# Two graph layers on one core: block 0's masks in the other half of the picks buffer, counts before features, and new orders

## The diff under test

Block 0's masks are written into the half of `picked` that block 1 will use, so all eight chunks have a place of their own; the sync engine loads block 1's columns one by one behind the picks that free them. The sync engine also issues the weights, which ScalarE issued before, and loads rows and features in another order. ScalarE does all of block 0's masks before any features. Block 0's sums go to `pa[:, 0:2]` (banks 4 and 5 of `ps`), and block 1's first sum no longer waits for `hid_low(0)`. Block 1's pads and reach are turned ahead of block 0's last sum. The orders of VectorE and ScalarE change in every block, and TensorE's turns in blocks 2 and 3.

```diff
@@ -205,9 +205,9 @@
         rden = carve([E], F32, 4)
 
         ps = ctx.enter_context(nc.psum_tensor("ps", [P, 8, BLK], F32))
-        agg = ps[:, 0:2, :]
         far = ps[:, 2:4, :]
         pa = ps[:, 4:8, :]
+        agg = [pa[:, 0:2, :]] + [ps[:, 0:2, :]] * (NB - 1)
...
@@ -260,30 +260,38 @@
 
                 sp.dma_start(picked[:, b % 2, c * E:(c + 1) * E, :], adj_cols[b, c]).then_inc(cols_loaded[b % 2][c], 16)
 
+            def load_w(n, w):
+                sp.dma_start(w_f[n], w.rearrange("(c p) n -> p c n", p=P)).then_inc(w_loaded[n], 16)
+
             def load_x(k):
                 sp.dma_start(x_in[k], x_v[FIRST[k]]).then_inc(x_loaded[k], 16)
 
             load_cols(0, 0)
+            load_rows(0)
             load_x(0)
+            load_cols(0, 1)
             load_x(1)
-            load_cols(0, 1)
-            load_rows(0)
+            load_cols(0, 2)
             load_x(2)
+            load_cols(0, 3)
             load_x(3)
-            load_cols(0, 2)
-            load_cols(0, 3)
-            load_x(4)
-            load_x(5)
             load_cols(0, 4)
             load_rows(1)
             load_cols(0, 5)
+            load_x(4)
+            load_cols(0, 6)
+            load_x(5)
+            load_cols(0, 7)
             load_x(6)
             load_x(7)
-            load_cols(0, 6)
-            load_cols(0, 7)
             load_rows(2)
+            for n, w in enumerate((W1, W2)):
+                load_w(n, w)
             for c in range(NB):
+                sp.wait_ge(picks_ready, c + 1)
                 load_cols(1, c)
+            for n, w in enumerate((Wq, Wk, WvT)):
+                load_w(n + 2, w)
             sp.dma_start(b1_col, b1.rearrange("(c p) -> p c", p=P),
                          allow_slow_non_contiguous=True).then_inc(b_loaded, 16)
             sp.dma_start(b2_row, b2.unsqueeze(0).to_broadcast([P, D])).then_inc(b_loaded, 16)
@@ -432,13 +440,14 @@
 
                 g = b * NB + c
                 dve.wait_ge(near_ready, g + 1)
+                masks = picked32[:, 1, c * E:(c + 1) * E, :] if b == 0 else near32[:, g % 2]
                 dve.wait_ge(cols_loaded[b % 2][c], 16 * (b // 2 + 1))
                 if b == 0 and c == NB - 1:
                     dve.wait_ge(total_ready, 1)
                 elif b == 0:
                     dve.wait_ge(tile_counted, (c + 1) * E + 2)
                 tiles = picked32[:, b % 2, c * E:(c + 1) * E, :]
-                nc.vector.tensor_tensor(tiles, tiles, near32[:, g % 2], ALU.bitwise_and).then_inc(picks_ready, 1)
+                nc.vector.tensor_tensor(tiles, tiles, masks, ALU.bitwise_and).then_inc(picks_ready, 1)
...
@@ -503,46 +518,48 @@
                 scale(c % LN, 2).then_inc(ln0_scale, 1)
 
 
+            scan(0, 0)
             ln0_a(0)
-            scan(0, 0)
+            scan(0, 1)
+            scan(0, 2)
             ln0_b(0)
             ln0_a(2)
             pick(0, 0)
-            scan(0, 1)
-            scan(0, 2)
             pick(0, 1)
-            split_h(0)
             scan_all(1)
+            ln0_b(2)
             pick(0, 2)
-            ln0_b(2)
             pick(0, 3)
             pick(0, 4)
             pick(0, 5)
             pick(0, 6)
             pick(0, 7)
             pad_first()
+            split_h(0)
             split_h(1)
             ln0_a(4)
+            scan(2, 0)
             split_h(2)
-            scan(2, 0)
+            ln0_b(4)
             scan(2, 1)
             scan(2, 2)
             split_h(3)
-            ln0_b(4)
             ln0_a(6)
+            scan(3, 0)
             split_h(4)
-            scan(3, 0)
             ln0_b(6)
-            split_h(5)
             scan(3, 1)
             scan(3, 2)
+            split_h(5)
+            w_low(0)
+            w_low(1)
             split_h(6)
+            pad_rows(1)
             split_h(7)
-            pad_rows(1)
 
...
             pick(1, 0)
+            pick(1, 1)
             hid_low(0)
-            pick(1, 1)
-            w_low(0)
-            w_low(1)
             pick(1, 2)
             pick(1, 3)
             scan_all(4)
+            pick(1, 4)
             w_low(2)
             w_low(3)
             w_low(4)
-            pick(1, 4)
+            scan_all(5)
             pick(1, 5)
-            scan_all(5)
+            pick(1, 6)
             add_residual(0)
             weights_low()
             scale_h(0)
-            pick(1, 6)
+            pick(1, 7)
             scan_all(6)
-            pick(1, 7)
-            scan(7, 0)
             h_low(0)
-            scan(7, 1)
-            scan(7, 2)
+            scan_all(7)
+            hid_low(1)
             pad_rows(2)
-            hid_low(1)
+            q_low(0)
             pick(2, 0)
-            q_low(0)
             v_low(0)
             pick(2, 1)
...
@@ -843,14 +853,12 @@
 
                 if c == 0:
                     act.wait_ge(reach_ready, 1)
-                if c >= 2:
-                    act.wait_ge(picks_ready, c - 1)
                 for e in range(E):
                     t = c * E + e
                     act.wait_ge(tile_counted, t + 1)
                     if t == 0:
                         nc.scalar.copy(first_counts[0:PICK], far[0:PICK, 0, :])
-                    last = nc.scalar.activation(near[:, c % 2, e, :], far[:, t % 2, :], ACT.Relu, scale=-256.0,
+                    last = nc.scalar.activation(picked[:, 1, t, :], far[:, t % 2, :], ACT.Relu, scale=-256.0,
                                                 bias=reach[:, 2 * NB:2 * NB + 1])
                     last.then_inc(count_read, 1)
                 act.wait_ge(count_read, c * E + E)
...
@@ -954,113 +962,137 @@
                 slot = adj_in[:, jb % NMASK].bitcast(U8)
                 nc.scalar.activation(slot, slot, ACT.Copy, scale=-1.0, bias=1.0).then_inc(flipped, 1)
 
-            def load_w(n, w):
-                act.dma_start(w_f[n], w.rearrange("(c p) n -> p c n", p=P)).then_inc(w_loaded[n], 16)
-
             def weights_high():
                 act.wait_ge(qk_w_done, 1)
                 nc.scalar.copy(wqk[0], wqk_ps).then_inc(qk_w_hi, 1)
 
             near_first(0)
             near_first(1)
+            near_first(2)
             ln0_std(0)
-            near_first(2)
-            ln0_h(0)
-            for n, w in enumerate((W1, W2, Wq, Wk, WvT)):
-                load_w(n, w)
             near_first(3)
+            near_first(4)
             ln0_std(2)
-            near_first(4)
             near_first(5)
             near_first(6)
             near_first(7)
+            ln0_h(0)
             ln0_h(1)
+            sum_signs(0)
             ln0_h(2)
-            sum_signs(0)
             ln0_h(3)
             ln0_std(4)
+            sum_signs(1)
             ln0_h(4)
-            sum_signs(1)
             ln0_h(5)
             ln0_std(6)
+            sum_signs(2)
             ln0_h(6)
+            sum_signs(3)
             ln0_h(7)
-            sum_signs(2)
-            sum_signs(3)
             act.wait_ge(b_loaded, 32)
-            hid_high(0)
             near_rows(1, 0)
             near_rows(1, 1)
+            hid_high(0)
             near_rows(1, 2)
             near_rows(1, 3)
-            for b in range(1, NB):
+            near_rows(1, 4)
+            for c in range(HC):
+                relu(0, c)
+            sum_signs(4)
+            near_rows(1, 5)
+            near_rows(1, 6)
+            sum_signs(5)
+            near_rows(1, 7)
+            weights_high()
+            act.wait_ge(w_lo, 5)
+            std_h(0)
+            store_x1(0)
+            relu_h(0)
+            load_xres(1)
+            sum_signs(6)
+            h_high(0)
+            sum_signs(7)
+            hid_high(1)
+            near_rows(2, 0)
+            q_high(0)
+            near_rows(2, 1)
+            v_high(0)
+            store_q(0)
+            near_rows(2, 2)
...
@@ -1198,12 +1230,12 @@
                 pe.wait_ge(picks_ready, NB * b + c + 1)
                 if c == 0:
                     pe.wait_ge(padded, b + 1)
-                if first and b >= 1:
+                if first and b >= 2:
                     pe.wait_ge(hid_lo, b)
                 for e in range(E):
                     for half in (h_hi, h_lo):
                         for d in range(DC):
-                            nc.tensor.matmul(agg[:, d, :], half[:, c * E + e, d * P:(d + 1) * P],
+                            nc.tensor.matmul(agg[b][:, d, :], half[:, c * E + e, d * P:(d + 1) * P],
                                              picked8[:, b % 2, c * E + e, :],
                                              start=(first and e == 0 and half is h_hi),
                                              stop=False, skip_group_check=True)
...
@@ -1295,12 +1327,13 @@
             for c in range(NB):
                 count_chunk(c)
             count_total()
-            for n in range(NB):
+            for n in range(NB - 1):
                 sum_picks(0, FIRST[n])
             pe.wait_ge(consts_ready, 5)
-            add_self(0)
```

(172 more changed lines are left out.)

## What the kernel has to compute

```python
# layer 0
_, idx = jax.lax.top_k(fake_edge_mask.astype(jnp.float32), N_NEIGHS)   # 16
res = jnp.sum(x[idx], axis=1) / N_NEIGHS
h = jax.nn.relu((x + res) @ W1 + b1);  out = h @ W2 + b2               # 256 -> 512 -> 256
# layer 1
q = s @ Wq.T;  k = s @ Wk.T;  v = s @ Wv.T
scores = jnp.where(adjacency.T, q @ k.T, NEG)
attn = jnp.where(mask, jax.nn.softmax(scores, axis=1), 0.0);  return attn @ v
# both
h = jnp.maximum(_layernorm(x, axis=-1), 0.0)
x = x + _L0_gnn_ref(h, adj, adj, W1, b1, W2, b2)
h = jnp.maximum(_layernorm(x, axis=-1), 0.0)
x = x + _L1_gnn_ref(h, adj, Wq, Wk, Wv)
```

## Baseline

| | |
|---|---|
| median of 3 runs | 1173.34 us (1172.84 to 1176.71) |
| profiled execution, its own time | 1169.69 us |
| span of the profile | 1167.9 us |
| busy share of the span: TensorE, VectorE, ScalarE, GpSimd | 94%, 76%, 59%, 31% |
| busy TensorE / granted TensorE clock, 0 to 20 us | 9.88 us / 0.98 |
| 20 to 40 us | 13.09 us / 0.68 |
| 40 to 60 us | 16.89 us / 1.00 |
| 60 to 80 us | 14.33 us / 1.00 |
| 80 to 100 us | 14.92 us / 0.83 |
| 100 to 160 us | 55.57 us |
| 160 to 200 us | 33.13 us / 0.83, then 0.91 |
| 530 to 1168 us | 625.66 us / 1.00 |
| ScalarE's last 15 masks of block 0, start to end | 36.75 to 48.83 us |
| last matmul of block 0's counts ends | 49.28 us |
| last features of block 0 cast to f16 | 79.36 us |
| block 0's self sums end | 86.11 us |

### Profiler output for the unedited kernel

One profiled execution on the slowest core, in us unless ns is written; L12 is line 12 of the kernel. 1 busy time (PEld: TensorE's weight loads), 2 busy tenths in 40 slices (PEclk: granted clock), 3 DMA queues, 4 the chain that ended last, 5 costly groups with the idle time before them and its releaser, 6 DMA issues.

```text
span 1167.9 us, 19698 instructions
## 1 busy us (share of the span) xinstructions
PE 1096.9 (94%) x6933; PEld 672.1 (58%) x6933; DVE 881.9 (76%) x981; ACT 684.5 (59%) x719; POOL 359.5 (31%) x188
## 2 busy tenths in 40 slices
PE   5878888999999998989999999999999999999988
PEld 1234544544555555536666666666666666666677
DVE  4568876779676413899888889889889889889880
ACT  4776586666877634436555555554555555465474
POOL 0002110102031021015443543543544434434464
PEclk8898999999999999999999999999999999999999
DMA  9312323242422121210001102102002002002010
GB/s 336 128 39 88 118 99 120 110 167 74 144 73 91 54 72 55 82 64 28 22 24 48 62 18 66 42 27 72 27 27 72 27 27 81 18 27 63 0 36 19
DMA packets 66649, 80.13 MB, mean 69 GB/s; under 512 B 4016, under 2 KB 50480, under 8 KB 66608
## 3 DMA queue, kind: packets, MB, share of 16 engines
q1 hardware_dynamic: 25200, 48.90, 12.5%
q10 hardware_dynamic: 41408, 30.68, 8.1%
HBM read 66.98 MB, written 12.58 MB: 68 GB/s over the span
## 4 chain that ended last, share of the span: by engine, by line
issue 66%; POOL 22%; PE 6%; ACT 2%; DVE 2%; POOLq 1%; ACTq 0%; DMA 0%; DVEq 0%
POOL region L384 17%; POOL region L372 3%; POOL region L369 2%; PE ps L1380 1%; PE ps L1382 1%; PE ps L1381 1%; PE ps L1151 1%; ACT v_lo L835 1%; ACT region L853 1%; PE ps L1206 1%; PE ps L1156 1%; PE ps L1154 1%; DVE region L473 0%; DVE region L413 0%; DVE region L466 0%
## 5 line engine op out<-in xcount | busy, mean ns | idle before, releaser
L384 POOL TENSOR_TENSOR region<-region 128x1024 f16<-128x1024 f32 x128 | 295.0, 2305 | 399.4 <-ACT region L1111 399.3
L1110 ACT ACTIVATE region<-region 128x1024 f16 (+1 forms) x128 | 135.1, 1056 | 289.7 <-DVE region L742 280.3
L1380 PE MATMUL ps<-v_hi,region 128*128 (+1 forms) x1024 | 280.6, 274 | 4.4 <-ACT region L1123 4.4
L1382 PE MATMUL ps<-v_hi,region 128*128 (+1 forms) x1024 | 280.1, 274 | 0.0
L1381 PE MATMUL ps<-v_lo,region 128*128 (+1 forms) x1024 | 279.5, 273 | 0.0
L1365 PE MATMUL ps<-region,kT_hi 128*128 (+1 forms) x1024 | 262.9, 379 | 7.7 <-DVE region L707 4.0
L1206 PE MATMUL ps<-region 128*128 128x512 fp8e4 x1024 | 232.8, 385 | 12.2 <-DVE region L466 7.3
L707 DVE SCALAR_TENSOR_TENSOR region<-region,ps 128x512 f32 (+2 forms) x256 | 168.3, 681 | 54.6 <-PE ps L1365 51.5
L720 DVE TENSOR_TENSOR region<-region 128x1024 f32<-128x1024 f32 x112 | 179.3, 1601 | 20.2 <-DVE region L707 14.8
L1206 PEld LDWEIGHTS ps<-region 128*128 128x128 f16 x1024 | 100.4, 99 | 134.2 <-issue 11.6
L1365 PEld LDWEIGHTS ps<-region,kT_hi 128*128 (+1 forms) x1024 | 99.8, 98 | 109.9 <-issue 10.3
(11 more groups left out here) (119 smaller groups left out, 1060.9 us busy)
## 6 DMA issues: line engine op xcount, KB each, us to landing
region<-in_adj_cols SPq DMA_DIRECT2D x64, 256.0 KB, 5.4
region<-in_adj ACTq DMA_DIRECT2D x64, 256.0 KB, 2.7
region<-in_adj SPq DMA_DIRECT2D x28, 512.0 KB, 3.4
x_scratch<-region ACTq DMA_DIRECT2D x8, 512.0 KB, 2.6
q_scratch<-region ACTq DMA_DIRECT2D x8, 512.0 KB, 3.4
region<-q_scratch SPq DMA_DIRECT2D x8, 512.0 KB, 4.2
region<-x_scratch SPq DMA_DIRECT2D x8, 512.0 KB, 3.4
out<-region SPq DMA_DIRECT2D x8, 512.0 KB, 3.0
```

Of the source, the lines that this page charges most:

```text
L384: nc.gpsimd.tensor_tensor(p_lo[:, slot], p_f[:, slot % 2], p_hi[:, slot], ALU.subtract).then_inc(p_ready, 1)
L1110: nc.scalar.activation(p_hi[:, slot], place, ACT.Exp)
L1380: nc.tensor.matmul(acc[:, e, 0:D + 1], hi, v_hi[:, tile, 0:D + 1], start=first, stop=False)
L1382: last = nc.tensor.matmul(acc[:, e, 0:D + 1], lo, v_hi[:, tile, 0:D + 1], start=False, stop=final)
```

## A guess before measuring

The prediction took TensorE, 94% of the span, to bound the kernel. It summed 17 us for the start, 2.5 for a pair of sums and 5 for later orders to about 25 us: 1148 us, range 1138 to 1160.

## On the chip

Change in run time: -2.7%.

The changed kernel takes 1142.47 us (median of 4 runs, 1140.53 to 1144.63) against 1174.11 (4 runs): ratio 0.9728, 95% interval 0.9703 to 0.9754. The profiled execution took 1140.53 us, with a span of 1138.7; TensorE's busy share of it is 96%, VectorE's 78%.

The account below looks back on a forecast made before the run.

Parts of the forecast that it names:

- the start: Blocks 0 and 1: block 1's first sum was to start near 75 us instead of 92.3, 17 us sooner.
- the later orders: Later orders were to shave TensorE's waits of 8.0 us for scans and 4.0 for low activations, counted as 5 us.
- a pair of sums at full clock: Block 1's first pair of sums, 9.69 us at a lowered clock, should take 7.1, worth 2.5 us more.
- Counts: Block 0's counting, done by about 49 us before, was to end near 32 us, 17 us sooner.
- Features: Block 0's last chunk of features was to come near 67 us instead of 79, some 12 us sooner.
- Block 0's self sums: The end of these sums on TensorE was to move from 86 to about 74 us.
- The wait that own banks removed: Block 1's first sum waited 4.22 us for the low hidden half; own banks were to take that away.
- The feared side: Sync queue brings rows and biases too late for VectorE's block 1 scans, new orders add waits: 1178 us; slower, chance 0.03.

## Looking back

### Why the prediction was right in its total and wrong in its parts

**The total.** Forecast was 1148 us, 25 less; measured were 1142.5, 31.6 less. The mechanisms named were the real ones, but two terms of the sum were mis-sized in opposite directions: the start by 5 to 8 us too large, the later orders by 12 to 15 too small. That the total came so near is in part luck.

**The main cause, which the forecast took for a small one.** With the later blocks' orders alone the old kernel took 1153.6 us, about 20 less; with the new start alone 1159.3, some 14 less. The forecast gave the later orders 5 us of the 12 that two waits of TensorE showed. The step that failed is that count of "5 us". It looked at two waits in the trace up to 300 us, 8.0 us for scans and 4.0 for low activations, took less than half of them, and put nothing down for what the clock loses behind a wait. The runs show what went in its place: TensorE's way from block 2's first sum to the second layer's first scores shrank from 303.4 to 284.4 us, by 12.0 us of idle time and by 7.0 us that the same matmuls take less, at a mean granted clock of 1.00 against 0.98. So the down projection of block 1, behind a wait of 3.71 us, took 8.22 us at a granted clock of 0.66, and after the change 5.51 at 1.00. With the later orders alone the stage took 285.2 us, with the start alone 303.6: its gain is the later orders' own.

**What made it go.** VectorE and ScalarE waited for each other. Between 135 and 285 us VectorE stood still 24.9 us for masks, 4.1 after the change; with the start alone it was still 25.0, and with the later orders alone 7.3. All its waits there together fell from 33.1 to 17.2 us, and ScalarE's wait for scans from 20.2 to 4.6. Scans lay behind the waiting picks, and TensorE's pads wait for the scans. The Trainium skill, "PSUM — Partial Sum Buffer", section "Engine vs sequencer instructions", calls the queues of ScalarE and VectorE strict FIFOs; the trace agrees: with the old orders of VectorE and ScalarE a pick of block 2 (L450) waited 2.87 us, and the scan behind it (L417) started 0.62 us after the pick had started:

```profile
157.60 0.69 DVE L450 TENSOR_TENSOR region<-region 128x512 uint32<-128x512 uint32 x1 [2.87 <-ACT region L870]
158.22 2.28 DVE L417 TENSOR_TENSOR_SCAN region<-region 128x1024 bf16<-128x1024 uint8 x1
```

That VectorE's and ScalarE's orders together carry most of the gain is shown: with both put back the kernel took 1156.8 us, 14.3 more. That it is the scans between the picks, and not another move in these orders, is argued from the waits. TensorE's later turns of pads and reach are the smaller part: put back alone they cost 5.4 us (1147.8 us), and with the other engines' old orders they gained at most 2.5; there TensorE stopped 5.30 us for another product of the same late VectorE. Which of VectorE's and ScalarE's two orders does more stays open.

**The start was forecast too large.** It was put at 17 us, plus 2.5 for a pair of sums at full clock. Alone it is worth 14.2, and on top of the later orders 11.2 (1153.6 to 1142.5). Four terms:

- Counts were to end near 32 us and ended at 35.5. The pace held (two tiles in about 1.65 us), but between two masks ScalarE loads a table for the square root, 1.28 us, in which TensorE idled 1.46, and the first matmuls again took about 0.6 us each until 11.2 us, against 0.38 later. They are as slow as those in the kernel before from 21 to 26 us at a granted clock of 0.50, but the profile shows no lowered clock for them.
- Features were to end near 67 us and ended at 69.0; the pace of 2.07 + 1.04 us and four sign sums of 2.1 was right. With the counts as late as 43.5 us, as in the run with the masks in two slots, all that follows came 8 to 9 us later and the kernel took 1150.1 us; so the end of the counts does set the features and the sums, as forecast.
- Block 0's self sums were to end near 74 us, block 1's first sum to start at 75; they ended at 80.1, and the sum started at 80.0. From the last cast at 69.0 TensorE still had the next-to-last sum, the turns of pads and reach and the last sum ahead of it, and the last low half was made behind the pad rows. The forecast had 8 us for this tail where it took 11.
- The pair of sums took 7.07 us instead of 9.69, as forecast, and TensorE was 15.0 us ahead behind it. By block 2's first sum the lead was 12.0: TensorE waited 2.39 us for a pick of block 2, where it had waited 0.28, and behind a wait of 3.09 us for a scan the granted clock was 0.72 (124 to 130 us).

**The wait that own banks removed.** It was 4.22 us and was counted whole inside the start. With shared banks the changed kernel showed 2.46 us of waiting and 1.7 more for sums at a lowered clock (granted clock 0.83 from 82 to 92 us; 1144.1 us in the runs, 4.2 us more in the profiled execution), so its size was about right, though the runs leave it between 1.6 and 4.2.

**The feared side.** The sync queue, which stops at each pick before block 1's columns, was to bring rows and biases late. It did not: in the changed kernel no wait of TensorE for a transfer remains but the first 3.7 us, and VectorE waits once for rows, 2.1 us until 4.9 us, and once for features, 3.2 us until 10.4 us (6.2 us before).

### What to carry to other kernels

When several engines each run a fixed order and the bottleneck engine shows many small waits, sum all of them over the stage, with what the clock loses behind them, before you price a reordering; here 12 us of idle time and 7 us of slowed matmuls went, where 5 had been counted. Look for the cause one engine further on: here two helpers that alternate through a two-slot buffer stood still for each other, and the stage got shorter when independent work was placed between the waiting instructions; moving the bottleneck engine's own wait gained at most 2.5 us without it. Ask whether a gain at the start lasts: here it did, 11.6 us of lead at block 2's first sum and 11.4 at the first scores, as the run with the start alone showed.

### What the runs showed of the hardware that was not expected

- A wait of the same length cost the clock in one run and not in another. At block 2's first pair of sums TensorE waited 2.39 us in the changed kernel and the pair took 7.08 us; with TensorE's turns put back it waited 2.38 us there and the pair took 8.77, with a granted clock of 0.72 from 138 to 144 us against 1.00:

```profile
135.22 7.08 PE L1238 MATMUL ps<-region 128*128 128x512 fp8e4 x32 [2.39 <-DVE region L450]
136.99 8.77 PE L1238 MATMUL ps<-region 128*128 128x512 fp8e4 x32 [2.38 <-DVE region L450]
```

- The square root among block 0's masks cost a table load of 1.28 us, and 1.61 us passed between two masks. The Trainium skill, "ScalarE: Activation LUTs", section "What ACT_TABLE_LOAD costs", gives 1283 ns, which the trace bears out, and a drain of about 1380 ns more, which does not show here: the load starts 0.11 us after the mask ahead of it ends, and the next mask 0.22 us after the load, beside the square root of 0.30.
- The part from the first scores to the end, which the change does not touch, took between 717.3 us (before) and 722.2 us (the start alone) in the profiled executions; a difference of a few microseconds in one profile is not a result.
